# Routed feed-forward layer with its sorted rows in 23 compact tiles, its weights loaded ahead, and TensorE products in the waits around it

### What does this kernel compute?

```python
x_red = x @ w_red
wg_n = wg / jnp.maximum(jnp.linalg.norm(wg, axis=1, keepdims=True), 0.0001)
logits = x_red @ wg_n.T
gates = jax.nn.softmax(logits, axis=1)
scores = jnp.max(gates, axis=1)
idx = jnp.argmax(gates, axis=1)
h = jnp.einsum('nc,ech->neh', x, W1) + b1[None]
h = jnp.take_along_axis(h, idx[:, None, None], axis=1)[:, 0, :]
h = jax.nn.gelu(h, approximate=False)
o = jnp.einsum('nh,ehc->nec', h, W2) + b2[None]
o = jnp.take_along_axis(o, idx[:, None, None], axis=1)[:, 0, :]
o = o * scores[:, None]
...
x = x + _L1_xattn_ref(_layernorm(x, axis=-1), ctx_1024, mask_BxS_ik0, ...)
x = x + _L1_ffn_ref(_layernorm(x, axis=-1), ...)
x = x + _L2_xattn_ref(ctx_1024, _layernorm(x, axis=-1), ...)
x = x + _L2_ffn_ref(_layernorm(x, axis=-1), ...)
x = x + _L3_xattn_ref(_layernorm(x, axis=-1), ctx_1024, ctx_1024, mask_Bx1x1xS2_ff0, ...)
x = x + _L3_ffn_ref(_layernorm(x, axis=-1), ...)
```

### What was edited?

Each expert's rows now begin at the next multiple of 128 behind those of the expert before, so that the buffer has 23 tiles and slot s is tile s of it. The scatter of all 16 tiles waits for one placement of all, made once the counts are complete, and the row loads are six transfers of four slots (the last of three). The 23 weight loads have a buffer each and are issued by SyncE and ScalarE in turn. The biases are put into a table per slot, and the experts' numbers are loaded into registers before the loop. TensorE gets products whose results nobody reads: 50 before the routed loop, 48 at the start of the last cross-attention and 6 at the start of the second, with 2 more behind the first norm in each. Some products, a Sigmoid and the first part of the gate's work change places. Declarations of buffers and views are left out.

```diff
@@ -945,6 +945,12 @@
         def wide_tensor(pe, A, following):
             WQ, WK, WV, WO = weights[A.kind]
 
+            def idle_products(n):
+
+                for _ in range(n):
+                    pe.matmul(bank[0][:], identB[:], onesB[:].unsqueeze(1).broadcast_to([P, 4, P]),
+                              start=True, stop=True)
+
             def pair(b, t):
                 return A.pairs + PAIRS * b + t
 
@@ -1071,10 +1077,12 @@
                 if u == 1 and behind:
                     out_product(b - 1, PAIRS * b + 6)
 
+            idle_products(6 if A.kind == "rows" else 48)
             pe.wait_ge(stage_done, A.stages)
             pe.wait_ge(w_in[layer_of[A.kind]], 16 * WIDE_LOADS[A.kind])
             pe.wait_ge(wq_ready, A.number + 1)
             norm(0)
+            idle_products(2)
             queries_keys(0, 0)
             values(0, 0, None)
             queries_keys(0, 1)
@@ -1452,8 +1460,7 @@
 EXPERTS = 8
 CAPACITY = 640
 SLOTS = TILES + EXPERTS - 1
-REGION = TOKENS
-ROWS = (EXPERTS - 1) * REGION + SLOTS * P
+ROWS = SLOTS * P
 CHUNK = 4
 ROUTED_CHUNKS = (SLOTS + CHUNK - 1) // CHUNK
 
...
@@ -1562,14 +1572,16 @@
     gexp_go, gexp_done = sem("gexp_go"), sem("gexp_done")
     count_done = sem("count_done")
     cleared = sem("cleared")
-    r_lg, r_best, r_pick, r_count = sem("r_lg"), sem("r_best"), sem("r_pick"), sem("r_count")
+    r_lg, r_pick, r_count = sem("r_lg"), sem("r_pick"), sem("r_count")
     r_step, r_place, r_scattered = sem("r_step"), sem("r_place"), sem("r_scattered")
     r_table, r_gate = sem("r_table"), sem("r_gate")
-    rows_in = [sem(f"rows_in{c}") for c in range(ROUTED_CHUNKS // 2)]
+    rows_in = [sem(f"rows_in{c}") for c in range(ROUTED_CHUNKS)]
+    w1_in = sem("w1_in")
     rows_turned, rowsT_ready = sem("rows_turned"), sem("rowsT_ready")
     r_up, r_hid, r_down, r_out = sem("r_up"), sem("r_hid"), sem("r_down"), sem("r_out")
     r_stored = sem("r_stored")
-    back_in = [sem(f"back_in{b}") for b in range(BATCH)]
+    BACK = (0, 0, 1, 1, 2, 2, 2, 2, 3, 3, 3, 3, 4, 4, 4, 4)
+    back_in = [sem(f"back_in{b}") for b in range(5)]
     prod_step, comb_step = sem("prod_step"), sem("comb_step")
     down_done = [None, sem("down_done3")]
     sh_up, sh_act, sh_prod = sem("sh_up"), sem("sh_act"), sem("sh_prod")
@@ -1821,19 +1833,21 @@
 
         return psum[:, (h % 2) * 2 * GROUP:(h % 2 + 1) * 2 * GROUP]
 
-    def key_products(pe, p):
-
-        for h in range(PK_HEADS):
+    def key_products(pe, p, lo, hi):
+
+        for h in range(lo, hi):
             c = (2 * h + p) * NK
             last = pe.matmul(bank[4][:, c:c + NK], WKQ[:, p * PK_HEADS + h, :], keysT[:, c:c + NK],
                              start=True, stop=True)
-        last.then_inc(ak_done, 1)
+        if hi == PK_HEADS:
+            last.then_inc(ak_done, 1)
 
     def tensor1(pe, A):
         weights_in(pe, A)
-        key_products(pe, 0)
+        key_products(pe, 0, 0, PK_HEADS)
+        key_products(pe, 1, 0, 4)
         norm_tensor(pe, A)
-        key_products(pe, 1)
+        key_products(pe, 1, 4, PK_HEADS)
 
         def similar(i, t):
 
@@ -1953,10 +1967,10 @@
                     lowered(first + 1, i + 1, t + 1)
 
         lowered(0, 0, 0)
-        act.activation(scratch[:, 3:4], gamma[:], ACT.Sigmoid)
         act.wait_ge(bn_ready, 1)
         inputs(0, 0, 0)
         inputs(1, 1, 1)
+        act.activation(scratch[:, 3:4], gamma[:], ACT.Sigmoid)
         copy_sims(0, 0, 0)
         inputs(2, 2, 2)
         steps1(act, step)
@@ -2087,10 +2101,17 @@
 
     def shared_up(pe, q):
 
+        shared_gate(pe, q)
+        shared_linear(pe, q)
+
+    def shared_gate(pe, q):
         g, u = q // 2, q % 2
         if q >= 2:
             pe.wait_ge(sh_act, q - 1)
         pe.matmul(bank[2 * u][:], SG[:, u, :], xnT_all[:, g * GROUP:(g + 1) * GROUP], start=True, stop=True)
+
+    def shared_linear(pe, q):
+        g, u = q // 2, q % 2
         pe.matmul(bank[2 * u + 1][:], SU[:, u, :], xnT_all[:, g * GROUP:(g + 1) * GROUP],
                   start=True, stop=True).then_inc(sh_up, 1)
 
@@ -2145,7 +2166,8 @@
         for g in groups_:
             pe.wait_ge(xnT_ready, GROUPS * A.index + g + 1)
             for i in range(TPG * g, TPG * g + TPG):
-                last = pe.matmul(bank[6][:, i * EXPERTS:(i + 1) * EXPERTS], xnT_all[:, i * P:(i + 1) * P],
+                home = bank[1 if k == 0 and g == GROUPS - 1 else 6]
+                last = pe.matmul(home[:, i * EXPERTS:(i + 1) * EXPERTS], xnT_all[:, i * P:(i + 1) * P],
                                  gateW[:, k, :], start=True, stop=True)
             if A.index == 2:
                 if g >= GROUPS - 2:
@@ -2263,38 +2285,35 @@
         dve.wait_ge(gate_w_step, 10)
         dve.tensor_copy(gateW[:, 0, :], bank[4][:, 0:8]).then_inc(gate_w_step, 1)
 
+    WAITING = 50
     UP_HOMES, DOWN_HOMES = (0, 1, 6), (2, 3, 7)
     PARTS = ((0, TILES - TPG), (TILES - TPG, TILES))
 
     def clear_routed(sp):
 
         sp.wait_ge(setup_done, 3)
-        n = ROWS // P
-        whole = routed_x.rearrange("(p n) d -> p n d", n=n)
-        for lo in range(0, n, 27):
-            sp.dma_start(whole[:, lo:lo + 27, :], zrow[:].unsqueeze(1).broadcast_to([P, 27, D])).then_inc(cleared, 16)
+        sp.dma_start(routed_x.rearrange("(p n) d -> p n d", n=SLOTS),
+                     zrow[:].unsqueeze(1).broadcast_to([P, SLOTS, D])).then_inc(cleared, 16)
         sp.dma_start(B2R[:].rearrange("p e d -> p (e d)"), w["b2pad"][0:EXPERTS, :].rearrange(
             "(o e) d -> o (e d)", o=1).broadcast_to([P, EXPERTS * D])).then_inc(cleared, 16)
 
+    def first_weights(eng, s):
+
+        e = eng.value_load(slot_expert[0:1, s:s + 1], min_val=0, max_val=EXPERTS - 1)
+        eng.dma_start(W1R[s], w["F1"][:, bass.ds(e, 1), :].rearrange("p a n -> p (a n)")).then_inc(w1_in, 16)
+
     def routed_sync(sp):
 
 
-        sp.wait_ge(r_table, 1)
-
-        def first_weights(s):
-            e = sp.value_load(slot_expert[0:1, s:s + 1], min_val=0, max_val=EXPERTS - 1)
-            sp.dma_start(W1R[s % 16], w["F1"][:, bass.ds(e, 1), :].rearrange("p a n -> p (a n)"))\
-              .then_inc(rows_in[s // (2 * CHUNK)], 16)
-
-        for s in range(16):
-            first_weights(s)
+        sp.wait_ge(r_table, 2)
+
+        for s in range(0, SLOTS, 2):
+            first_weights(sp, s)
         sp.wait_ge(r_scattered, 16 * TILES)
-        for s in range(SLOTS):
-            row = sp.value_load(slot_row[0:1, s:s + 1], min_val=0, max_val=ROWS // P - 1)
-            sp.dma_start(XS[:, s, :], routed_x[bass.ds(row * P, P), :]).then_inc(rows_in[s // (2 * CHUNK)], 16)
-        for s in range(16, SLOTS):
-            sp.wait_ge(r_up, s - 15)
-            first_weights(s)
+        for c in range(ROUTED_CHUNKS):
+            lo, hi = CHUNK * c, min(CHUNK * c + CHUNK, SLOTS)
+            sp.dma_start(XS[:, lo:hi, :], routed_x[lo * P:hi * P, :].rearrange("(s p) d -> p s d", p=P))\
+              .then_inc(rows_in[c], 16)
         for s in range(SLOTS):
             if s % CHUNK == CHUNK - 1 or s == SLOTS - 1:
                 lo = s - s % CHUNK
@@ -2321,7 +2340,7 @@
     def turn_rows(pe, c):
 
         lo, hi = CHUNK * c, min(CHUNK * c + CHUNK, SLOTS)
-        pe.wait_ge(rows_in[c // 2], 32 * (min(CHUNK * (c // 2 * 2 + 2), SLOTS) - CHUNK * (c // 2 * 2)))
+        pe.wait_ge(rows_in[c], 16)
         if c >= 2:
             pe.wait_ge(rowsT_ready, c - 1)
         for s in range(lo, hi):
@@ -2344,13 +2363,13 @@
                 pe.wait_ge(r_hid, s - 2)
             for h in range(2):
                 last = pe.matmul(bank[UP_HOMES[s % 3]][:, h * P:(h + 1) * P],
-                                 W1R[s % 16][:, h * P:(h + 1) * P],
+                                 W1R[s][:, h * P:(h + 1) * P],
                                  XST[:, s * P:(s + 1) * P], start=True, stop=True)
             last.then_inc(r_up, 1)
 
         def down(s):
 
-            e = pe.value_load(slot_expert[0:1, s:s + 1], min_val=0, max_val=EXPERTS - 1)
+            e = experts[s]
             pe.wait_ge(r_hid, s + 1)
             if s >= 3:
                 pe.wait_ge(r_out, s - 2)
@@ -2360,7 +2379,11 @@
                                  start=h == 0, stop=h == 1)
             last.then_inc(r_down, 1)
 
-        pe.wait_ge(r_table, 1)
+        for _ in range(WAITING):
+            pe.matmul(bank[0][:], identB[:], onesB[:].unsqueeze(1).broadcast_to([P, 4, P]), start=True, stop=True)
+        pe.wait_ge(r_table, 2)
+        experts = [pe.value_load(slot_expert[0:1, s:s + 1], min_val=0, max_val=EXPERTS - 1) for s in range(SLOTS)]
+        pe.wait_ge(w1_in, 16 * SLOTS)
         turn_rows(pe, 0)
         turn_rows(pe, 1)
         for s in range(SLOTS + 2):
@@ -2374,18 +2397,20 @@
     def scalar2(act, A):
         weights_in(act, A)
         norm_scalar(act, A)
-        act.wait_ge(r_best, 1)
+        act.wait_ge(r_table, 1)
         act.activation(gt["e8"][:], gt["t1"][:], ACT.Exp).then_inc(r_gate, 1)
```

(106 more changed lines are left out.)

### What does the profiler show before the change?

One profiled execution on the slowest core, in us unless ns is written; L12 is line 12 of the kernel. 1 busy time (PEld: TensorE's weight loads), 2 busy tenths in 40 slices (PEclk: granted clock), 3 DMA queues, 4 the chain that ended last, 5 costly groups with the idle time before them and its releaser, 6 DMA issues.

```text
span 1500.7 us, 30581 instructions
## 1 busy us (share of the span) xinstructions
PE 1293.0 (86%) x9530; PEld 925.1 (62%) x9530; DVE 991.8 (66%) x3513; ACT 872.8 (58%) x1860; POOL 713.0 (48%) x968
## 2 busy tenths in 40 slices
PE   5999889999999778888787888434789999998998
PEld 2454457777777567777764554334467777776565
DVE  5657376666667689999966555512676666665466
ACT  3666556666666478878755666312456666664421
POOL 4442045555554399999963332301554444442400
PEclk9999999999999889999999999657899999998999
DMA  2007000000000540000000000123000000000000
GB/s 68 19 19 249 28 8 5 4 3 2 2 3 4 152 128 1 1 1 0 1 1 1 1 2 1 41 83 106 15 12 4 3 3 3 3 1 1 1 15 14
DMA packets 40433, 37.96 MB, mean 25 GB/s; under 512 B 4481, under 2 KB 36497, under 8 KB 39825
## 3 DMA queue, kind: packets, MB, share of 16 engines
q1 hardware_dynamic: 39312, 34.66, 7.3%
q0 software_dynamic: 1024, 2.10, 0.5%
HBM read 24.29 MB, written 12.45 MB: 24 GB/s over the span
## 4 chain that ended last, share of the span: by engine, by line
PE 65%; DVE 13%; ACT 8%; issue 8%; POOL 3%; SPq 2%; DMA 1%; DVEq 0%; ACTq 0%; POOLq 0%
PE bank L1005 8%; PE bank L1040 8%; PE bank L1018 7%; PE bank L971 4%; PE bank L992 4%; PE bank L972 3%; DVE sb_both L2051 3%; PE bank L984 3%; POOL sb_KM L1977 3%; PE bank L435 3%; PE bank L492 2%; ACT sb_KM L652 2%; PE bank L2550 2%; PE bank L2084 2%; PE bank L2085 2%
## 5 line engine op out<-in xcount | busy, mean ns | idle before, releaser
L1307 POOL TENSOR_TENSOR sb_both<-sb_both,sb_winv 128x512 f32<-128x512 f32 x256 | 261.3, 1042 | 322.6 <-DVE sb_winv L1219 322.5
L1109 ACT ACTIVATE sb_both<-sb_both,sb_wneg 128x256 f32<-128x256 f32 x512 | 253.0, 495 | 128.2 <-DVE sb_wneg L1213 128.2
L1977 POOL TENSOR_TENSOR sb_KM<-sb_OT 128x1024 f32<-128x1024 f32 x128 | 240.2, 1916 | 16.8 <-ACT sb_OT L1927 8.2
L1213 DVE CUSTOM_DVE_ANT_0 sb_both<-bank,sb_pen 128x256 f32<-128x256 f32 x512 | 182.2, 420 | 0.0
L1865 PE MATMUL bank<-sb_ident,sb_both 128*128 128x128 f32 x1024 | 137.3, 285 | 46.6 <-DVE sb_both L2051 24.3
L2051 DVE SCALAR_TENSOR_TENSOR sb_both<-sb_KM,sb_best,bank 128x1024 f32<-128x1024 f32 x128 | 158.8, 1273 | 14.3 <-ACT bank L1945 14.2
L1945 ACT ACTIVATE bank<-sb_KM 128x1024 f32<-128x1024 f32 x128 | 130.0, 1024 | 49.7 <-DVE sb_both L2051 30.8
L1865 PEld LDWEIGHTS bank<-sb_ident,sb_both 128*128 128x128 f32 x1024 | 118.4, 146 | 60.8 <-DVE sb_both L2051 34.7
L1018 PE MATMUL bank<-sb_ident,sb_both 128*128 128x128 f32 x1024 | 134.9, 275 | 17.4 <-DVE sb_QT L1226 14.6
L1018 PEld LDWEIGHTS bank<-sb_ident,sb_both 128*128 128x128 f32 x1024 | 118.8, 142 | 36.7 <-issue 22.5
L1005 PE MATMUL bank<-sb_KM 64*128 64x256 f32 x1024 | 129.6, 393 | 0.0
(11 more groups left out here) (318 smaller groups left out, 2530.5 us busy)
## 6 DMA issues: line engine op xcount, KB each, us to landing
routed_x<-sb_zrow SPq DMA_DIRECT2D x5, 1728.0 KB, 14.6
sb_ctxT_in<-in_ctxT SPq DMA_DIRECT2D x24, 128.0 KB
sb_VP<-in_F SPq DMA_DIRECT2D x15, 128.0 KB, 2.5
sb_W1ALL<-routed_x SPq DMA_DIRECT2D x23, 64.0 KB, 1.8
routed_out<-sb_both SPq DMA_DIRECT2D x5, 256.0 KB, 2.3
sb_XO<-in_ctx SPq DMA_DIRECT2D x8, 128.0 KB, 2.1
sb_WKQ<-in_WKQ SPq DMA_DIRECT2D x1, 1024.0 KB, 8.7
sb_F<-in_F SPq DMA_DIRECT2D x1, 1024.0 KB
```

The source lines that it names most:

```text
L1109: last = act.activation(p, p, ACT.Exp, scale=-1.0, bias=wneg[:, t % 4, h, i:i + 1], accum_out=wsum[:, t % 4, h, i:i + 1])
L1213: dve.tensor_tensor_reduce(PRW[:, t % 4, h, i, :], s[:, h, i, :], mask, -1.0, BIG, ALU.add, ALU.min, wneg[:, t % 4, h, i:i + 1]).then_inc( ...
L1307: pool.tensor_tensor(p, p, winv[:, t % 4, :, i:i + 1].broadcast_to([P, 2, SEQ]), ALU.mult).then_inc(w_norm, 1)
L1977: pool.tensor_tensor(dst, s[:, h, 0, :].unsqueeze(2).broadcast_to([P, NK, NK]), s[:, h, 1, :].unsqueeze(1).broadcast_to([P, NK, NK]), ALU. ...
```

### What were the times without the change?

| | before |
|---|---|
| median of 3 runs | 1500.57 us (1500.33 to 1504.86) |
| profiled execution, its own time | 1502.46 us |
| its span | 1500.7 us |
| mean granted TensorE clock | 0.949 |
| TensorE busy | 1293.0 us, 86% |
| VectorE busy | 991.8 us, 66% |
| ScalarE busy | 872.8 us, 58% |
| GpSimd busy | 713.0 us, 48% |

### What happened to the run time?

Run time went down by 2.3%.

The changed kernel took 1468.07 us (median of 4 runs, 1465.52 to 1469.79) against 1501.26 us for the kernel before in the same session. The ratio is 0.9773, with a 95% interval of 0.9751 to 0.9795: 33.2 us less, or by the interval about 31 to 37. The profiled execution took 1468.57 us, with a span of 1466.8 us and a mean granted clock of 0.966.

What follows compares the result with a forecast made beforehand. TensorE was taken to wait mostly for transfers in the third feed-forward layer, paced by SyncE's queue; 23 us there, 3 to 4 at the last cross-attention and 1 to 2 elsewhere made 28 of 1500.6: 1472 us, range 1463 to 1482.

Steps and rivals of the forecast that it cites:

- That SyncE's queue sets the pace, at 1.1 us an issue: Third feed-forward layer: 23 row loads, issued behind the weight loads in 25.25 us, 1.1 us each, keep TensorE waiting.
- The first row product 9 us earlier: Third feed-forward layer: scatter ends near 985 us, then some 3 us for landing and one load; TensorE starts near 988, against 997.
- The loop shorter by 7 + 2 + 5 = 14 us: Routed loop: 7.0 us late-weights wait and about 2 of a row wait go; issue gaps, held registers, low clock give about 5.
- 3 to 4 us from the 48 products: Last cross-attention: the products fill TensorE's 12.0 us wait, and the 12.08 us of work behind it loses about 3 to 4.
- 1 to 2 us from small moves: Elsewhere in the kernel: small moves may give 1 to 2 us.
- The strongest way to the other side: Single placement delays scatter beyond the old loads' start, 48 and 50 low-clock products hold TensorE: 1508 us; slower, chance 0.02.

### Why was the prediction right, and in which steps it missed?

**The outcome and its main cause.** 1472 us was forecast and 1468.07 measured, inside the range of 1463 to 1482. The main cause is that SyncE no longer reads a register for the address of every row load. With that one thing put back, on a kernel whose transfers were ordered as before the change, the time rose from 1475.30 to 1494.20 us and the routed layer, from its first gate product to its last output, from 70.0 to 88.3 us. The layer took 91.3 us before and 65.8 us after. Its 25.5 us so divide into 18.2 for the fixed addresses, 4.2 for the rest of the transfers (weights ahead on two queues with a buffer each, six row loads in place of 23, each chunk of rows awaited by itself), and 3.1 for everything else in it. The division holds for pieces taken back in that order. Six joined loads that each read a register were not run; they would read 17 registers fewer, so that part of the 18.2 us could also have come from joining.

**That SyncE's queue sets the pace, at 1.1 us an issue: right, but its reason was not seen.** The prediction gave 1.1 us for each row load without asking what it is made of, and put the gain down to weight loads that are out of the way and to one plain load in place of many. With fixed addresses the 23 single loads were issued in 10.78 us, with registers in 25.04 us, so 0.62 us of each issue is the register's load and the address made from it. With fixed addresses, 23 loads in place of six changed the layer by 0.6 us. The forecast did not hang on the reason, as it gave each chunk a single load: issued 1.1 us apart instead of 0.5, the six would still come faster than TensorE's 4.5 us a chunk (an estimate, not run). The Trainium skill, "DMA: Bandwidth & Descriptors", section "Latency and other measured facts", gives a floor of about 600 ns for a `tensor_load`; the difference of (25.04 - 10.78) / 23 = 0.62 us per row load, which holds the address's arithmetic too, agrees. The page "SBUF — State Buffer", section "The DMA setup-cost knee", of the Trainium skill advises the largest single transfers for work that is bound by transfers; here, where the loads only had to keep ahead of TensorE, six in place of 23 gave 0.6 us.

**The first row product 9 us earlier: right, by steps that cancel.** Measured from the first gate product it came 9.6 us earlier. Moving the early gate work behind the normalisation was to bring the count-dependent arithmetic forward by 3 us; it came 17.65 us behind the last tiles' x before and 12.35 us after, 5.3 us sooner. From there to the first scatter 2.5 us were counted and 3.4 passed. The landing of the scatter and the first row load were to take 3 us; they took from 978.48 to 982.88, 4.4 us. So 2.3 us too little was met by 0.9 and 1.4 us too little the other way. The order on VectorE alone is worth 2.3 us to the first row product, by the run that put it back.

**The loop shorter by 7 + 2 + 5 = 14 us: nearly right.** It went from 42.0 to 26.1 us, by 15.9. Both waits went, as forecast. The 5 us for the low clock, the issue gaps and the held registers came in at 6.8, but not through the 50 products: without them the kernel took 1468.42 us, and the loop's head ran 4.6 us at a granted clock of 0.50 either way. Of the 6.8 us, 3.9 were there already in the kernel with the register in each row load, whose loop took 29.0 us outside its waits against 32.9 before. Before, the clock stood at 0.50 not only at the head but again for the 4 us behind the 7.0 us wait for weights; after, in a loop without that wait, it stood at 1.00 from 987.8 us to the end. How much each of the three gave was not separated.

**3 to 4 us from the 48 products: not borne out.** They do fill the wait. In the pair of traces, the part from the first norm product to the first scores went from 6.73 to 5.23 us, and from the layer's last output to the last output product of the cross-attention 2.0 us went. But six traces with the products spread from 335.3 to 339.8 us over that way, and the one without them took 339.2, so that even the 2.0 us can't be put down to them. The products end 3 us before the norm, and the granted clock of the stretch was 0.89, not 1.00. The first norm product also came 1.3 us later behind the last output than before (13.1 against 11.8 us). It took 12.6 to 13.1 us in the five traces that have both the 50 and the 48 products, and 11.6 both in the one without the 50 and in the one without the 48. Whether the two sets together cause it stays open.

**1 to 2 us from small moves: too low.** At the head of the second feed-forward layer, where some products and a Sigmoid change places, a landmark came 2.8 us sooner, and 2.3 to 3.3 us sooner in the seven traces that have the moves. The head of the last layer became 1.5 us shorter; a product of the shared expert is put ahead of the gate products there. No run took either out alone. The second cross-attention became 1.3 us shorter, and 2.6 us longer again without the 6 and the 2 unread products, so that these gains come from the products and not from a move.

**Not foreseen.** 4.6 of the 33.9 us between the two profiled spans lie before the change acts, in products that run 2.09 us in one trace and 1.14 in the other. That leaves 29.3 us in this pair, close to the 28 that were summed. But the second feed-forward layer took 282.2 us in this trace and 277.9 to 278.8 in six others with the same code there, so that some 4 us of chance stand against the change as well. That 29.3 lies so near to 28 is in part luck, as the steps missed by 1 to 3 us each and these differences are larger. How much of the 33.2 us between the medians comes from such differences can't be read from them.

**The strongest way to the other side**, extra products that hold TensorE past its work at the lower clock and a scatter later than the old loads, did not come about: the 50 ended 16 us and the 48 3 us before they could hold anything up, and the row loads began at 979.76, not 987.31 us (36.6 and 39.3 us behind the first gate product).

### What carries over to other kernels?

Where a queue issues many small transfers, look at the time between two issues before their number: a queue that reads each address from SBUF was more than twice as slow here as one with fixed addresses, and a data layout that makes the address a constant (sorted rows packed to whole tiles) took 18.2 us out of the layer. Once the addresses were constants, fewer transfers gave 0.6 us more. The remaining register loads were issued ahead of the wait here, on two queues that had time to spare. Products issued to hold TensorE's clock are of no use when they end long before the work they are meant for: 50 that ended 16 us early changed nothing.

### What did the runs show of the hardware?

- A row load of 64 KB was issued by SyncE every 0.47 us with a fixed address (23 in 10.78 us) and every 1.1 us with one from a register (23 in 25.04 us).
- The six joined loads of 256 KB took a median of 4.8 us from issue to landing, and single ones of 64 KB 2.0 us. The first row product came 39.8 and 40.0 us behind the first gate product, so that the first slots were ready at nearly the same time in both forms.
- The granted clock was 0.90 over the 50 products, 0.74 over the 8.1 us of idle time behind them, 0.50 over the 7.9 us after that, and 0.50 for the first 4.6 us of dense work, with or without the products.
- The same instructions, from the start to the second cross-attention's first norm, took from 189.0 to 196.6 us in eight traces. A change of a few microseconds in a kernel of this length is better read from a stretch of the trace than from two medians.
